# Adding the mixer's biases through an extra fp32 product on TensorE instead of GpSimd additions to h

## The chip, the cores and the metric

One core of a Trainium2 chip runs the whole kernel. The metric is the device time of one execution in microseconds; the median of the runs is compared. Engines: PE is TensorE, DVE is VectorE, ACT is ScalarE, POOL is GpSimd, SP is SyncE, which only issues DMAs here. Lnnn is a line of the kernel.

## What is computed

Eight images of 256 x 256 go through three stages: a three-level Haar wavelet tokenizer (L0_tok) with learned band weights, a state-space mixer (L0_attn), and a gated feed-forward with fake quantisation (L0_ffn). The change touches the mixer's output only:

```python
def _L0_attn_ref(x, A, Wb, bb, Wc, bc, Wd, bd, Wdelta, bdelta):
    delta = softplus(einsum('btc,ch->bth', x, Wdelta) + bdelta)
    ...
    h = exp(A_log_cum) * cumsum(B_shift, axis=1)
    out = einsum('bth,hc->btc', h, Wc) + bc + einsum('btc,cd->btd', x, Wd) + bd
    return out

h = _L0_tok_ref(x, ...)
h = h + _L0_attn_ref(_layernorm(h), ...)
h = h + _L0_ffn_ref(_layernorm(h), ...)
```

The two vectors `bc` and `bd` (256 numbers each) are added to every row of the residual `h`.

## The kernel before

The images are handled in two halves of four images. Each half is laid over 128 partitions with R = 8 rows of C = 256 floats in each partition, so `h[:, half]` is 128 x 8 x 256. The order of the work is written out by hand for every engine, and semaphores join the engines; nothing is reordered by a scheduler.

Around the change the order is this. DVE synthesises `h` of a half (L1022, L1024), takes its moments (L1028), and ACT (L801) and DVE (L1043) normalise its rows into `xn`. PE transposes the rows (L422, `xn_transposed`), ACT brings them out of PSUM into `xnT` (L812, tile early), and PE makes the projections (L552). Projections give z for ACT's softplus (L821 to L825) and the state's input. DVE adds the step size (L1089), scans it (L1103), makes log decay (L1107) and state input (L1096); ACT makes the decays (L831, L832); DVE makes the state (L1113, L1114, L1117), which ends in `hT_ready`. PE's `mix_direct` (L568) multiplies `xnT` by `Wd` into four banks per half, each bank holding two rows (2 x 256 floats); `mix_state` (L580) adds `hT` times `Wc` to the same banks and signals `mix_done` once per bank. DVE's `add_mix` (L1125) adds a bank to `h`, takes its moments (L1028), and goes to the next one.

PE's order is: projections(0), mix_direct(0, three banks), four matmuls `keep_warm` on data of no use (L427), transposes of half 1's first four rows, mix_direct(0, last bank), transposes of half 1's other four rows, projections(1), mix_state(0), mix_direct(1), mix_state(1), the transposes of FFN weights (L422 from raw), then eleven `keep_warm` that wait for the first maximum of the second normalisation, and the transpose of the global maximum (from xtop). The FFN's first products (L624) follow the quantisation of the input (L1206, L1207).

The biases: SP loads both vectors to all 128 partitions (L338, 256 KB). POOL waits until DVE has the first half's moments and adds the two vectors (L399). When ACT and DVE have normalised a half and DVE has made its state (`hT_ready`), POOL adds the sum to `h`, two rows at a time, in four additions per half (L393), each of which signals `biased`. `add_mix` waits for `mix_done` and for `biased` of its pair of rows. Between the two halves' mixing, DVE also takes maxima of the FFN weights (L1068), their scales (L1073 to L1076), and clamps rounded weights (L1083).

Of the kernel before, what the change touches and what calls it, by code (L numbers as in the profile page):

```python
# [12 lines left out]
def build_tower(nc, x, dot_weights, mixer_weights, channel_params, row_params, gate_rows, up_rows, down_rows, out):  # L13
    fp32, bf16, i16 = mybir.dt.float32, mybir.dt.bfloat16, mybir.dt.int16
    ALU, ACT, AX = mybir.AluOpType, mybir.ActivationFunctionType, mybir.AxisListType

    P = 128
    IMAGES, T, C, _ = x.shape
    HALVES = 2
    B = IMAGES // HALVES  # L20
    S = P // B
    R = T // S
# [16 lines left out]
    with ExitStack() as ctx:  # L39
        def sb(name, shape, dt=fp32):  # L40
            return ctx.enter_context(nc.sbuf_tensor(name, shape, dt))

        def sem(name):
            return ctx.enter_context(nc.semaphore(name))
# [41 lines left out]
        ones = sb("ones", [P, P])  # L86
# [15 lines left out]
        wc_t = mixer_w[:, 2 * CH * HID + CH * C:]  # L102
        cols = sb("cols", [P, 5])
        bias10 = sb("bias10", [1, NW])
        bias_rows = sb("bias_rows", [P, 2 * C])
        wg_f = raw.take([P, TILES, C])
        wu_f = raw.take([P, TILES, C])
        wdn_f = raw.take([P, CH, TILES * P])
# [19 lines left out]
        h = rec[0]  # L128
# [74 lines left out]
        def own(half, k):  # L203
            return bank[OWN[half] + k]
# [34 lines left out]
        delta_ready, bbar_ready = sem("delta_ready"), sem("bbar_ready")  # L239
        alog_ready, edn_ready, eup_ready, hT_ready = sem("alog_ready"), sem("edn_ready"), sem("eup_ready"), sem("hT_ready")  # L240
        mix_done, mix_added = sem("mix_done"), sem("mix_added")
        bias_in, biased = sem("bias_in"), sem("biased")
        own_ready, mask_ready = sem("own_ready"), sem("mask_ready")
        acol_parts, acol_ready = sem("acol_parts"), sem("acol_ready")
        winv_ready, wi_ready, wq_ready = sem("winv_ready"), sem("wi_ready"), sem("wq_ready")
# [83 lines left out]
        @block.sync  # L329
        def _(sp_eng):  # L330
            xv = x.rearrange("(h b) (s r) c o -> h (b s) r (c o)", h=HALVES, s=S)
            for n, rows in enumerate(FIRST_LOADS):
                if n % 2 == 0:
                    sp_eng.dma_start(xt[:, 0, rows, :], xv[0][:, rows, :]).then_inc(x_in[n], 16)
            sp_eng.dma_start(wT[:, :], dot_weights).then_inc(wT_in, 16)
            sp_eng.dma_start(xt[:, 1, :, :], xv[1]).then_inc(x_in[-1], 16)
            sp_eng.dma_start(bias10[:, :], row_params[0:1, 2 * C:2 * C + NW]).then_inc(rows_sem, 16)
            sp_eng.dma_start(bias_rows[:, :], row_params[0, 0:2 * C].partition_broadcast(P)).then_inc(bias_in, 16)  # L338
            sp_eng.dma_start(cols[:, :], channel_params).then_inc(col_in, 16)
            sp_eng.dma_start(wg_f[:, :, :], gate_rows).then_inc(gate_in, 16)  # L340
            sp_eng.dma_start(wu_f[:, :, :], up_rows).then_inc(up_in, 16)
            sp_eng.dma_start(wdn_f[:, :, :], down_rows).then_inc(down_in, 16)
            sp_eng.dma_start(mixer_w[:, :], mixer_weights).then_inc(mixer_in, 16)
            ov = out.rearrange("(h b) (s q r) c -> h q (b s) (r c)", h=HALVES, s=S, r=2)
            on_dve = 0
            for n in range(NPAIR):
                for cut in ((slice(0, 2 * C),) if n < NPAIR - 1 else (slice(0, C), slice(C, 2 * C))):
                    if n in POOL_PAIRS:
                        sp_eng.wait_ge(res_ready, POOL_PAIRS.index(n) + 1)
                    else:  # L350
                        on_dve += 1
                        sp_eng.wait_ge(dve_res_ready, on_dve)
                    sp_eng.dma_start(ov[n // (R // 2)][n % (R // 2)][:, cut], res[:, n, cut]).then_inc(stored, 16)
            sp_eng.wait_ge(stored, 16 * (NPAIR + 1))


        @block.gpsimd
        def _(pool):
            seq = Steps(pool, pool_seq)
            seq.mark(nc.gpsimd.memset(ident[:, :], 0.0))  # L360
            seq.link(nc.gpsimd.memset(ones[:, :], 1.0))
            nc.gpsimd.affine_select(out=ident[:, :], in_=ident[:, :], compare_op=ALU.not_equal, fill=1.0, base=0,
                                    pattern=[[-1, P]], channel_multiplier=1).then_inc(ident_ready, 1)

            seq.link(nc.gpsimd.affine_select(out=same_image[:, :], in_=ones[:, :], compare_op=ALU.is_ge, fill=0.0,
                                             base=0, pattern=[[-S, B], [0, S]], channel_multiplier=1))
            nc.gpsimd.affine_select(out=same_image[:, :], in_=same_image[:, :], compare_op=ALU.is_ge, fill=0.0,
                                    base=S - 1, pattern=[[S, B], [0, S]], channel_multiplier=-1).then_inc(pool_seq, 1)
            seq.n += 1

            seq.link(nc.gpsimd.memset(own_strip[:, :], 0.0))
            for b in range(B):
                step = nc.gpsimd.affine_select(out=own_strip[:, :], in_=own_strip[:, :], compare_op=ALU.not_equal, fill=1.0,
                                               base=-S * b, pattern=[[-1, S]], channel_multiplier=1)
                if b == B - 1:
                    step.then_inc(own_ready, 1)
                else:
                    seq.link(step)
            for k, scale in enumerate((0.25, 0.0625, 0.015625, 0.015625)):
                seq.mark(nc.gpsimd.memset(level_scale[:, k:k + 1], scale))  # L380
            seq.mark(nc.gpsimd.memset(wabs[:, 2, CH:TILES], 1.0))
            seq.link(nc.gpsimd.memset(restart[:, :], 1.0))
            seq.link(nc.gpsimd.memset(restart[:, 0:PAIR:T], 0.0))
            for half in range(HALVES):
                seq.link(nc.gpsimd.memset(edn[:, half, 0:PAIR:T], 1.0))
            nc.gpsimd.memset(eps[:, :], EPS).then_inc(consts, 1)

            def add_bias(half):

                pool.wait_ge(hT_ready, half + 1)  # L390
                for n in range(R // 2):
                    rows = h[:, half, 2 * n:2 * n + 2, :]
                    nc.gpsimd.tensor_tensor(rows, rows, bias.unsqueeze(1).to_broadcast([P, 2, C]),  # L393
                                            ALU.add).then_inc(biased, 1)

            pool.wait_ge(bias_in, 16)
            pool.wait_ge(stats_ready, 1)
            bias = bias_rows[:, 0:C]
            seq.link(nc.gpsimd.tensor_tensor(bias, bias, bias_rows[:, C:2 * C], ALU.add))  # L399
            for half in range(HALVES):  # L400
                pool.wait_ge(xn_ready, XN_FIRST[half] + ACT_ROWS[half])
                pool.wait_ge(xn_late_ready, LATE_FIRST[half] + R - ACT_ROWS[half])
                add_bias(half)


            for m, u in enumerate(POOL_UNITS):
                pool.wait_ge(silu_ready, u + 1)
                pool.wait_ge(up_out, m + 1)
                nc.gpsimd.tensor_tensor(act[:, u, :], up_s[:, m % UPS, :], silu[:, u % SIL, :],  # L409
                                        ALU.mult).then_inc(pool_act_ready, 1)  # L410
            for n in POOL_PAIRS:
                half, g = divmod(n, R // 2)
                pool.wait_ge(scaled_ready, POOL_PAIRS.index(n) + 1)
                nc.gpsimd.tensor_tensor(res[:, n, :], scaled[:, n % 4, :],  # L414
                                        h[:, half, 2 * g:2 * g + 2, :].rearrange("p r c -> p (r c)"),
                                        ALU.add).then_inc(res_ready, 1)
# [3 lines left out]
        def _(pe):  # L420
# [138 lines left out]
            def mix_direct(half, banks):  # L559

                for n in banks:
                    if n == 2:
                        pe.wait_ge(relu_ready, half + 1)
                    if n == 3:
                        pe.wait_ge(bbar_ready, half + 1)
                    for i in range(2):
                        for c in range(CH):
                            nc.tensor.matmul(own(half, MIX[n])[:, i * C:(i + 1) * C], xnT[:, half, c, (2 * n + i) * P:(2 * n + i + 1) * P],  # L568
                                             wd_t[:, c, :], start=(i == 0 and c == 0), stop=False,
                                             skip_group_check=True)  # L570

            def mix_state(half, banks):
# [349 lines left out]
        def _(dve):  # L922
# [196 lines left out]
            def add_mix(half, pairs):  # L1119

                for n in pairs:
                    dve.wait_ge(mix_done, half * R // 2 + n + 1)
                    dve.wait_ge(biased, half * R // 2 + n + 1)
                    rows = h[:, half, 2 * n:2 * n + 2, :].rearrange("p r c -> p (r c)")
                    tt(rows, own(half, (2, 3, 0, 1)[n])[:, :], rows, ALU.add).then_inc(mix_added, 1)  # L1125
                    dve.wait_ge(mix_added, half * R // 2 + n + 1)
                    moments(1, half, n)
# [234 lines left out]
```

## Time and profile before

| what | value |
|---|---|
| median of 2 runs | 140.56 us (140.5 to 140.63) |
| the profiled execution's own time | 139.71 us |
| its span, first to last instruction | 137.6 us |
| mean granted TensorE clock in it | 0.940 of 2.4 GHz |
| busy DVE / PE / ACT / POOL | 122.7 / 109.2 / 79.0 / 32.5 us |

The span is the trace's time axis; 2.1 us of the execution's own time lie outside it. In a row of the timeline stand start, duration, engine, line, operation, what it writes and reads, the shapes, and in brackets how long the engine had idled and what ended that. An fp32 matmul shows as two records; rows of one kind are merged with a count. Durations of matmuls include the time that a result takes through the pipeline, so spacing between starts tells the rate.

### The profile page before, as it was taken

How to read it: one execution, taken by the hardware profiler on the slowest of the kernel's cores; microseconds unless marked ns; L12 is line 12 of the kernel's file. 1: busy time of each engine (PE TensorE's matmuls, PEld its weight loads, DVE VectorE, ACT ScalarE, POOL GpSimd, SP SyncE). 2: the span in 40 equal slices, each digit the busy share in tenths (PEclk: the TensorE clock that was granted, in tenths of full speed). 3: DMA queues.
4: the chain of work that ended last, by engine and by line, in shares of the span. 5: the costliest groups of instructions: out<-in, count | busy, mean ns of one | idle time of the engine just before them, and what ended most of it. 6: DMA issues, size and time to landing. Idle time of an engine off the chain costs nothing.

```text
span 137.6 us, 1919 instructions
## 1 busy us (share of the span) xinstructions
PE 109.2 (79%) x643; PEld 73.3 (53%) x649; DVE 122.7 (89%) x252; ACT 79.0 (57%) x150; POOL 32.5 (24%) x47
## 2 busy tenths in 40 slices
PE   0569979993999977999996086699999996996900
PEld 0558958992836846388885031355354362763500
DVE  0599989999999999999999998789898998999990
ACT  3204325313946099489618996469999973991000
POOL 6300000002000001920490000026674630025800
PEclk9999999999689999999999658689999999999995
DMA  3999930000000000000000000000000000002475
GB/s 92 360 419 340 420 132 2 0 0 0 0 0 2 5 0 0 0 0 0 0 5 0 2 0 0 0 0 0 0 0 5 0 2 0 0 5 76 152 207 175
DMA packets 3035, 8.26 MB, mean 60 GB/s; under 512 B 466, under 2 KB 722, under 8 KB 2898
## 3 DMA queue, kind: packets, MB, share of 16 engines
q1 hardware_dynamic: 2738, 7.62, 15.4%
q10 hardware_dynamic: 288, 0.52, 1.0%
q8 instruction: 5, 0.08, 0.2%
q14 instruction: 4, 0.03, 0.1%
HBM read 6.05 MB, written 2.10 MB: 59 GB/s over the span
## 4 chain that ended last, share of the span: by engine, by line
DVE 66%; issue 12%; PE 10%; ACT 6%; DMA 3%; POOL 1%; DVEq 0%; ACTq 0%; POOLq 0%
DVE stats L1028 4%; DVE middle L1251 4%; DVE h L1125 4%; DVE state_mem L1258 4%; DVE early L1015 4%; DVE wabs L1068 4%; DVE xmax L1131 3%; DVE amax L1222 3%; DVE early L1018 3%; PE bank L624 3%; DVE raw L1283 3%; PE bank L482 3%; DMA early<-in_x 3%; PE bank L422 3%; ACT raw L910 3%
## 5 line engine op out<-in xcount | busy, mean ns | idle before, releaser
L624 PE MATMUL bank<-state_mem,wqT 128*128 128x512 bf16 x78 | 19.4, 398 | 0.8 <-DVE state_mem L1212 0.5
L409 POOL TENSOR_TENSOR early<-raw,state_mem 128x512 f32<-128x512 f32 x10 | 12.8, 1277 | 26.4 <-ACT raw L910 26.4
L393 POOL TENSOR_TENSOR h<-h,bias_rows 128x512 f32<-128x512 f32 x8 | 10.1, 1291 | 28.7 <-DVE state_mem L1117 28.7
L903 ACT ACTIVATE state_mem<-bank,gscale 128x512 f32<-128x512 f32 x22 | 15.1, 751 | 2.5 <-PE bank L624 2.4
L427 PE MATMUL bank<-restart,ident 128*128 128x512 bf16 x35 | 11.4, 470 | 5.3 <-DVE xmax L1131 5.1
L637 PE MATMUL bank<-wqT,middle 128*128 128x256 bf16 (+1 forms) x96 | 12.8, 274 | 2.4 <-DVE middle L1251 2.4
L568 PE MATMUL bank<-mixer_w,early 128*128 128x256 f32 x64 | 14.5, 382 | 0.0
L1222 DVE TENSOR_REDUCE amax<-early 128x1 f32<-128x1024 f32 x11 | 13.2, 1210 | 0.3 <-POOL early L409 0.3
L624 PEld LDWEIGHTS bank<-state_mem,wqT 128*128 128x128 bf16 x80 | 7.6, 101 | 11.0 <-issue 2.2
L568 PEld LDWEIGHTS bank<-mixer_w,early 128*128 128x128 f32 x64 | 11.9, 190 | 2.6 <-issue 1.1
L801 ACT ACTIVATE early<-h,nmr,rstd 128x256 f32<-128x256 f32 x23 | 11.9, 587 | 1.6 <-DVE nmr L1036 1.6
L637 PEld LDWEIGHTS bank<-wqT,middle 128*128 128x128 bf16 (+1 forms) x96 | 8.3, 97 | 7.2 <-DVE middle L1251 3.8
L746 ACT ACTIVATE early<-bank 128x512 f32<-128x512 f32 x8 | 4.5, 598 | 12.1 <-PE bank L422 12.1
L1028 DVE BATCH_NORM_STATS2 stats<-h 128x6 f32<-128x512 f32 x16 | 10.6, 696 | 0.3
L918 ACT ACTIVATE raw<-early,ainv 128x512 int16<-128x512 f32 x14 | 8.7, 707 | 2.9 <-DVE ainv L1247 2.9
L1230 DVE SCALAR_TENSOR_TENSOR early<-bank,gscale,state_mem 128x512 f32<-128x512 f32 x12 | 8.9, 745 | 1.6 <-ACT state_mem L903 0.9
L427 PEld LDWEIGHTS bank<-restart,ident 128*128 128x128 bf16 x39 | 4.5, 118 | 9.8 <-DVE xmax L1131 4.9
L482 PE MATMUL bank<-wT,early 128*128 128x96 f32 x48 | 9.2, 352 | 0.0
L414 POOL TENSOR_TENSOR early<-state_mem,h 128x512 f32<-128x512 f32 x4 | 5.5, 1384 | 13.9 <-DVE state_mem L1258 13.9
L482 PEld LDWEIGHTS bank<-wT,early 128*128 128x128 f32 x48 | 8.0, 205 | 0.1
L665 PE MATMUL bank<-ident 128*128 128x128 f32 x20 | 4.1, 393 | 4.9 <-DMA early<-in_x 4.9
L552 PE MATMUL bank<-early,mixer_w 128*64 128x512 f32 x32 | 7.4, 601 | 0.7 <-ACT early L812 0.7
(150 smaller groups left out, 220.9 us busy)
## 6 DMA issues: line engine op xcount, KB each, us to landing
out<-early SPq DMA_DIRECT2D x7, 256.0 KB, 2.8
early<-in_x SPq DMA_DIRECT2D x1, 1024.0 KB, 9.0
wT<-in_dot_weights SPq DMA_DIRECT2D x1, 784.0 KB, 7.0
raw<-in_gate_rows SPq DMA_DIRECT2D x1, 768.0 KB, 11.1
raw<-in_up_rows SPq DMA_DIRECT2D x1, 768.0 KB, 12.3
raw<-in_down_rows SPq DMA_DIRECT2D x1, 768.0 KB, 13.5
early<-in_x ACTq DMA_DIRECT2D x2, 256.0 KB, 4.9
early<-in_x SPq DMA_DIRECT2D x2, 256.0 KB, 4.7
```

Of the source, the lines that this page charges most:

```text
L393: nc.gpsimd.tensor_tensor(rows, rows, bias.unsqueeze(1).to_broadcast([P, 2, C]), ALU.add).then_inc(biased, 1)
L409: nc.gpsimd.tensor_tensor(act[:, u, :], up_s[:, m % UPS, :], silu[:, u % SIL, :], ALU.mult).then_inc(pool_act_ready, 1)
L427: nc.tensor.matmul(into[:, :], ident16[:, :], restart[:, 0:PAIR // 2].bitcast(bf16), start=True, stop=True)
L482: nc.tensor.matmul(own(half, 0)[:, 0:3 * S], bandT[:, half, 4 * b + r, :], wT1[:, b, :, r::4], start=(m + r == 0), stop=(m == 2 and r == 3 ...
L568: nc.tensor.matmul(own(half, MIX[n])[:, i * C:(i + 1) * C], xnT[:, half, c, (2 * n + i) * P:(2 * n + i + 1) * P], wd_t[:, c, :], start=(i ...
L624: last = nc.tensor.matmul(dst[:, :], w, xqT[:, k, c, :], start=(c == 0), stop=(c == CH - 1))
L637: return nc.tensor.matmul(down_bank(n, i)[:, i * C:(i + 1) * C], act_q[rows, unit_of[t, k], q * P:(q + 1) * P], wdT[rows, t, :], start=sta ...
L801: nc.scalar.activation(xn[:, half, r, :], h[:, half, r, :], ACT.Identity, bias=nmr[:, norm, half, r:r + 1], scale=rstd[:, norm, half, r:r ...
L903: nc.scalar.activation(silu[:, u % SIL, :], bank[2 * (u % 3)][:, :], ACT.Silu, scale=gscale[:, 0, t:t + 1]).then_inc(silu_ready, 1)
L1028: last = nc.vector.bn_stats(stats[:, norm, half, 2 * n:2 * n + 2, :].rearrange("p r k -> p (r k)"), h[:, half, 2 * n:2 * n + 2, :].rearran ...
L1222: nc.vector.tensor_reduce(amax[:, m:m + 1], act[:, 2 * m:2 * m + 2, :].rearrange("p a t -> p (a t)"), AX.X, ALU.max, apply_absolute_value= ...
L1230: stt(act[:, u, :], bank[2 * (u % 3) + 1][:, :], gscale[:, 1, t:t + 1], silu[:, u % SIL, :], ALU.mult, ALU.mult).then_inc(act_ready, 1)
```

## The change

The two vectors are loaded as one row (partition 0 only, 2 KB). POOL adds them as soon as they are there, twice, into `bias_row`, which is the sum side by side for two rows (1 x 512). POOL's eight additions to `h` and the semaphore `biased` are gone. In `mix_direct` every bank gets a product ahead of the others: the row of ones (1 x 128) times `bias_row` (1 x 512), fp32, which starts the accumulation group; the four products with `Wd` no longer start it. Before the first of these PE waits for `bias_ready`.

```diff
-        bias_rows = sb("bias_rows", [P, 2 * C])
+        bias_parts = sb("bias_parts", [1, 2 * C])
+        bias_row = sb("bias_row", [1, 2, C])
...
-            sp_eng.dma_start(bias_rows[:, :], row_params[0, 0:2 * C].partition_broadcast(P)).then_inc(bias_in, 16)
+            sp_eng.dma_start(bias_parts[:, :], row_params[0:1, 0:2 * C]).then_inc(bias_in, 16)
...
-            def add_bias(half):
-
-                pool.wait_ge(hT_ready, half + 1)
-                for n in range(R // 2):
-                    rows = h[:, half, 2 * n:2 * n + 2, :]
-                    nc.gpsimd.tensor_tensor(rows, rows, bias.unsqueeze(1).to_broadcast([P, 2, C]),
-                                            ALU.add).then_inc(biased, 1)
-
             pool.wait_ge(bias_in, 16)
-            pool.wait_ge(stats_ready, 1)
-            bias = bias_rows[:, 0:C]
-            seq.link(nc.gpsimd.tensor_tensor(bias, bias, bias_rows[:, C:2 * C], ALU.add))
-            for half in range(HALVES):
-                pool.wait_ge(xn_ready, XN_FIRST[half] + ACT_ROWS[half])
-                pool.wait_ge(xn_late_ready, LATE_FIRST[half] + R - ACT_ROWS[half])
-                add_bias(half)
-
+            for i in range(2):
+                nc.gpsimd.tensor_tensor(bias_row[:, i, :], bias_parts[:, 0:C], bias_parts[:, C:2 * C],
+                                        ALU.add).then_inc(bias_ready, 1)
...
+                    if half == 0 and n == 0:
+                        pe.wait_ge(bias_ready, 2)
+                    nc.tensor.matmul(own(half, MIX[n])[:, :], ones[0:1, :], bias_row[:, :, :].rearrange("p i c -> p (i c)"),
+                                     start=True, stop=False, skip_group_check=True)
                     for i in range(2):
                         for c in range(CH):
                             nc.tensor.matmul(own(half, MIX[n])[:, i * C:(i + 1) * C], xnT[:, half, c, (2 * n + i) * P:(2 * n + i + 1) * P],
-                                             wd_t[:, c, :], start=(i == 0 and c == 0), stop=False,
+                                             wd_t[:, c, :], start=False, stop=False,
                                              skip_group_check=True)
...
-                    dve.wait_ge(biased, half * R // 2 + n + 1)
```

PE's queue from the first projections to the second state products, before. L552 is a projection, L568 mix_direct, L427 keep_warm, L422 a transpose, L580 mix_state:

```order
L552 MATMUL bank<-early,mixer_w 64x512 x8
L568 MATMUL bank<-mixer_w,early 128x256 x12
L427 MATMUL bank<-restart,ident 128x512 x4
L422 MATMUL bank<-ident,early 128x128 x8
L568 MATMUL bank<-mixer_w,early 128x256 x4
L422 MATMUL bank<-ident,early 128x128 x8
L552 MATMUL bank<-early,mixer_w 64x512 x8
L580 MATMUL bank<-mixer_w,state_mem 64x256 x16
L568 MATMUL bank<-mixer_w,early 128x256 x16
L580 MATMUL bank<-mixer_w,state_mem 64x256 x16
```

The last bank of half 0 and the start of half 1 in the changed kernel, where L556 is the new product, L560 mix_direct, L410 a transpose, L540 a projection and L572 mix_state:

```order
L415 MATMUL bank<-restart,ident 128x512 x4
L410 MATMUL bank<-ident,early 128x128 x8
L556 MATMUL bank<-bias_row,ones 128x512
L560 MATMUL bank<-mixer_w,early 128x256 x4
L410 MATMUL bank<-ident,early 128x128 x8
L540 MATMUL bank<-early,mixer_w 64x512 x8
L572 MATMUL bank<-mixer_w,state_mem 64x256 x16
L556 MATMUL bank<-bias_row,ones 128x512
L560 MATMUL bank<-mixer_w,early 128x256 x4
```

Nothing has changed place on PE; one product of 512 columns stands ahead of each bank's four of 256: three before the keep_warm of half 0, one between the two groups of transposes, four in half 1.

POOL's queue before, from its last set-up work on. L399 adds the two vectors, L393 adds to `h`, L409 and L414 belong to the FFN:

```order
L386 MEMSET eps 128x1
L399 TENSOR_TENSOR bias_rows<-bias_rows 128x256
L393 TENSOR_TENSOR h<-h,bias_rows 128x512 x8
L409 TENSOR_TENSOR early<-raw,state_mem 128x512 x10
L414 TENSOR_TENSOR early<-state_mem,h 128x512 x4
```

And the same stretch of POOL's queue in the changed kernel:

```order
L387 MEMSET eps 128x1
L391 TENSOR_TENSOR bias_row<-bias_parts 1x256 x2
L397 TENSOR_TENSOR early<-raw,state_mem 128x512 x10
L402 TENSOR_TENSOR early<-state_mem,h 128x512 x4
```

The eight additions are gone, and the one addition of vectors has become two on one partition, which wait for nothing but their DMA.

## Rows read from the trace of the kernel before

**Rows 1.** The page: busy time, and the chain's shares by engine.

```profile
PE 109.2 (79%) x643; PEld 73.3 (53%) x649; DVE 122.7 (89%) x252; ACT 79.0 (57%) x150; POOL 32.5 (24%) x47
DVE 66%; issue 12%; PE 10%; ACT 6%; DMA 3%; POOL 1%; DVEq 0%; ACTq 0%; POOLq 0%
```

**Rows 2.** Timeline, 42 to 60 us: half 0's mixing and half 1's transposes.

```profile
42.83 5.45 PE L568 MATMUL bank<-mixer_w,early 128*128 128x256 f32 x24
...
48.33 0.81 PE L427 MATMUL bank<-restart,ident 128*128 128x512 bf16 x3
...
51.48 1.89 PE L568 MATMUL bank<-mixer_w,early 128*128 128x256 f32 x8
...
52.75 2.18 ACT L812 ACTIVATE early<-bank 128x512 f32<-128x512 f32 x4
...
53.21 1.04 PE L422 MATMUL bank<-ident,early 128*128 128x128 f32 x8
...
54.98 3.70 PE L552 MATMUL bank<-early,mixer_w 128*64 128x512 f32 x16 [0.74 <-ACT early L812]
...
56.98 0.69 ACT L821 ACTIVATE state_mem<-bank,cols 128x512 f32<-128x512 f32 x1 [2.05 <-PE bank L552]
...
58.80 0.63 ACT L825 ACTIVATE state_mem<-state_mem 128x512 f32<-128x512 f32 x1
...
59.94 0.69 DVE L1089 TENSOR_TENSOR state_mem<-state_mem 128x512 f32<-128x512 f32 x1
```

**Rows 3.** Timeline, 62 to 73 us: half 1's mixing, and VectorE's clamps.

```profile
62.28 7.17 PE L568 MATMUL bank<-mixer_w,early 128*128 128x256 f32 x32
...
66.90 0.55 DVE L1083 TENSOR_SCALAR raw<-raw 128x1536 bf16<-128x1536 int16 x1
67.15 5.11 POOL L393 TENSOR_TENSOR h<-h,bias_rows 128x512 f32<-128x512 f32 x4 [7.76 <-DVE state_mem L1117]
...
69.38 3.73 PE L580 MATMUL bank<-mixer_w,state_mem 64*64 64x256 f32 x32
...
71.36 1.32 DVE L1083 TENSOR_SCALAR raw<-raw 128x1536 bf16<-128x1536 int16 x1
...
72.68 0.68 DVE L1125 TENSOR_TENSOR h<-bank,h 128x512 f32<-128x512 f32 x1
```

**Rows 4.** Timeline of PE from 19.4 us: short and 512-column fp32 products.

```profile
19.20 0.38 PE L504 MATMUL bank<-bias,ones 1*128 1x10 f32 x2
19.51 1.62 PE L452 MATMUL bank<-middle,ident 128*128 128x512 f32 x4
20.97 0.61 PE L452 MATMUL bank<-middle,minus_ident 128*128 128x256 f32 x2
```

**Rows 5.** Timeline of DVE from 12.6 us: second half's analysis, and the L338 issue.

```profile
3.25 0.35 SPq L338 DMA_DIRECT2D bias_rows<-in_row_params  x1
...
DMA to landing us min/median/max: 9.6/9.6/9.6
...
13.21 1.23 DVE L960 TENSOR_TENSOR early<-early 128x1024 f32<-128x1024 f32 x1
...
17.75 0.49 DVE L977 TENSOR_TENSOR picked<-bank,strip_mask 128x320 f32<-128x320 f32 x1 [0.71 <-PE bank L493]
...
L399 POOL TENSOR_TENSOR bias_rows<-bias_rows x1: 725/725/725, 32.8 to 32.8; 128x256 f32<-128x256 f32 x1
```

**Rows 6.** PE, 79 to 91 us, and windows (busy PE, PEld, DVE, ACT, POOL; PEclk; DMA).

```profile
79.65 4.20 PE L427 MATMUL bank<-restart,ident 128*128 128x512 bf16 x10 [5.08 <-DVE xmax L1131]
...
87.84 3.08 PE L624 MATMUL bank<-state_mem,wqT 128*128 128x512 bf16 x8 [0.52 <-DVE state_mem L1212]
...
76.00:77.00 1.00, 0.00 (x0) 0.00 (x0) 0.96 (x3) 1.00 (x3) 0.00 (x0) 0.81 0.00 0
...
87.00:88.00 1.00, 0.48 (x5) 0.18 (x3) 0.64 (x2) 0.57 (x1) 0.00 (x0) 0.50 0.00 0
...
90.00:91.00 1.00, 1.00 (x9) 0.53 (x8) 1.00 (x2) 0.47 (x1) 0.00 (x0) 0.87 0.00 0
```

More of the change, by code:

```diff
@@ L241, in build_tower @@
         mix_done, mix_added = sem("mix_done"), sem("mix_added")
-        bias_in, biased = sem("bias_in"), sem("biased")
+        bias_in, bias_ready = sem("bias_in"), sem("bias_ready")
         own_ready, mask_ready = sem("own_ready"), sem("mask_ready")
```

## The prediction

> **What bounds the kernel now.** I read the page first. VectorE is busy for 122.7 of 137.6 us and carries 66% of the chain of waits, TensorE 10%, GpSimd 1% [rows 1]. So GpSimd's additions are worth something only where VectorE waits for them or is disturbed by them, and work added to TensorE costs something only where TensorE becomes later than VectorE's own queue. The table of waits settles the first point: among VectorE's waits there is none for the additions L393. They run from 67.15 to 72.26 us in half 1, and VectorE takes up that half's mixing at 72.68, when the fourth addition is already done [rows 3]. The second point I read from the timeline in two stretches, 42 to 60 us and 62 to 73 us, looking on TensorE for gaps that could take the new products in, and on VectorE for how long after TensorE it comes.
>
> **Removed: GpSimd's additions and VectorE's wait for them.** As a wait they are worth nothing, as shown. But they disturb one instruction. The clamp L1083 takes 0.55 us at 66.90, before GpSimd starts, and 1.32 us at 71.36, with GpSimd adding until 72.26 [rows 3]. Same shape, 0.77 us more: it looks blocked until the addition is through. After the change this is 0.55 us, and VectorE would be free at 71.9. The Trainium skill, page "SBUF — State Buffer", section "Who interferes with whom", has it as an exclusive lock: a VectorE operation in a two-port mode and a GpSimd operation exclude each other for a whole instruction. By that rule the clamp waits for GpSimd's end and needs some 0.4 us of its own, and the trace agrees. Of the 0.77 us only as much reaches the end as VectorE doesn't then wait for TensorE, which is the next part.
>
> **Added: eight fp32 products of 512 columns on TensorE.** The price of one: in half 1 sixteen products of 256 columns go from 62.28 to 69.38, when the next kind starts, 0.444 us each [rows 3]. A product of 512 columns is twice that, 0.89 us. From above: one of 512 and one of 256 columns (two records each) go from 19.51 to 20.97 [rows 4], so the first costs at most 1.46 - 0.44 = 1.02. From below: a product that also has one row of weights, but 10 columns, goes from 19.20 to 19.51, 0.31 us [rows 4]. I take 0.89, since the new ones differ from the sixteen in the number of input rows and columns, and the 512 columns are what they have in common with the dear row.
>
> Half 0. Three products come in front of the keep_warm matmuls: 3 x 0.89 = 2.67 us. TensorE has room there: keep_warm ends at 49.14 and the fourth bank starts at 51.48, and between lie only eight transposes, which take 1.04 us when nothing holds them up (the group at 53.21) [rows 2]. So 2.34 - 1.04 = 1.30 us is idle time, in which it waits for ACT's rows, and 1.37 us are left over. The fourth product adds 0.89: the second group of transposes ends 2.26 us later. ACT's four copies are done at 54.93, 0.545 us each, so that the last starts at 54.38 against transposes that end at 54.25: 0.13 us of cover [rows 2]. The projections of half 1 start 2.1 us later than 54.98.
>
> What this does on VectorE: softplus ends at 58.80 + 0.63 = 59.43 now [rows 2], and would at 61.5. VectorE wants it at 59.94 and stands behind it 1.5 us; queued behind that wait are its scan, the state input, half 0's mix additions and the state of half 1. All of it comes 1.5 us later, the second clamp ends at 72.68 + 1.5 - 0.77 = 73.4.
>
> Half 1. From the projections on TensorE has no gap: it goes from 54.98 to the end of mix_state at 73.11 with projections, state products, sixteen products, state products [rows 2, 3]. Four new products lie in it, 3.56 us. With the 2.1 us from half 0, the second mix_state starts 5.66 us later, at 75.0. Its first bank is ready after a quarter of 3.73 us, now at 70.3 plus some 0.1 of pipeline, then at 76.1. VectorE took that bank at 72.68 because its own queue brought it there; TensorE had a lead of 2.3 us. So the lead is used up, VectorE waits from 73.4 to 76.1, and is 2.1 + 3.56 - 2.3 = 3.4 us later than before. The other banks come every 0.93 us and VectorE needs about 1.3 for each, so it waits only once. The clamp's saved 0.77 us lies within this wait and is worth nothing. What follows on VectorE to the global maximum is a queue of its own, so the 3.4 us stay.
>
> **Moved and shrunk: the load and GpSimd's addition of the vectors.** The DMA falls from 256 to 2 KB; nothing waits for its queue before 40 us but small loads, so I cost that at nothing. PE's new wait for bias_ready is met long before 42 us. But GpSimd now adds as soon as the load is there: issued at 3.25 and landing 9.6 us later [rows 5], some 12.9 us, perhaps a little before, and it adds twice, where one addition with 256 elements to a partition took 0.725 us [rows 5]. VectorE is then at additions with both operands in SBUF (L960 at 13.21). The lower bound is 0, if they don't meet in any resource. The upper one: both additions hold VectorE up, 1.45 us, less the 0.71 us that VectorE waits for TensorE at 17.75 [rows 5], 0.75 us. I take 0.2, since GpSimd's start may as well fall behind a VectorE instruction and cost it nothing. The same page and section of the Trainium skill speaks against the change here: a VectorE operation with two SBUF inputs excludes a GpSimd operation that reads SBUF, whichever starts first keeps the lock. By it the sum would be up to 0.55 us more than mine, without it 0.2 less; no row shown here has such a pair of operations side by side.
>
> **Sum.** 3.4 + 0.2 = 3.6 us later. The profiled execution took 139.71 us, which would be 143.3. It lies 0.85 under the median of the runs; on the median of 140.56 the time is 144.2 us, 2.6% more. What a measurement of this kernel can tell from no change is about 2%, or 2.8 us.
>
> **Rivals.**
>
> B, the clock gives part of it back. TensorE idles from 74.6 to 79.65, its granted clock falls from 2.4 to 1.2 GHz in the microsecond after 76, ten keep_warm take 4.20 us, and it is low again at 87 and in part of the microsecond after 90 [rows 6]. The first eight FFN products go from 87.84 with 385 ns for each, on the chain's path. In the changed kernel TensorE ends its mixing and weight transposes about 5.5 us later, and VectorE only 3.4 to 3.6, so the idle time falls from 5 to some 3 us. If the clock then stays high until the FFN, the stretch from 87.84 to about 90.3 that ran at half the clock takes half the time, 1.2 us less: 143.0. For it: the first fall came within 2 us of idling. Against it: for that very reason 3 us of idling may be as bad, keep_warm at full clock is shorter and leaves a longer gap behind it, and before the FFN's first products there are gaps in any case.
>
> C, dearer: a product costs 1.02 (8 x 0.13 = 1.0 more) and the early additions block VectorE fully (0.55 more). 145.8 us. For it is the row at 19.51; against it, that stretch includes the start behind short products.
>
> D, the other side: a product with one input row is cheap. At 0.31 us each, three (0.93) vanish in the 1.30 us of idle time, the fourth adds 0.31 - 0.13 = 0.18, half 1 adds 1.24, together 1.4, less than TensorE's lead of 2.3. The softplus is then in time, the clamp's 0.77 us are freed, and VectorE takes the bank at 71.9: 139.8 us, not slower. It decides at the price of a product: 8 x price - 1.30 - 0.13 - 2.3 = 0 gives 0.47 us; under that TensorE stays ahead. For it: only one of 128 input rows is in use. Against it: the time of the rows at 19.51 and 20.97 follows the columns. The Trainium skill, "TensorE: Matmul & The Clock Gate", section "Why this matters for your kernels", says a single matmul of few input rows takes the time of a full one and that the gain comes from running several in distinct row groups at once; here the neighbours use all rows, so by that rule D fails. No run so far shows a pair of that kind.
>
> **Chances.** Forecast 0.68 (its own range 143.2 to 145.0), B 0.15, C 0.09, D 0.08. Of the forecast's, 0.63 lies above 143.4 us, with C's that is 0.72 slower; B, the low edge of the forecast and half of D make 0.25 the same; the rest of D, with some luck at the clock, 0.03 faster. The range that leaves out no more than 2 in 10 goes from 142.3 (beyond B) to 145.8 (C).
>
> **What would show it.** New products 0.89 us apart from their followers; projections of half 1 near 57.1; mix_state of half 1 near 75; VectorE's L1089 waiting for ACT about 1.5 us; the first addition of half 1 waiting for TensorE, some 2.7 us, at about 76.1; both clamps 0.55 us. It is wrong if VectorE does not wait for TensorE before that addition, if projections of half 1 start on time, or if FFN products from about 91 us run at 2.4 GHz.

## The result, and the profile after

| what | before | changed |
|---|---|---|
| median of the comparison | 140.53 us (10 runs, 139.37 to 141.6) | 147.54 us (11 runs, 144.98 to 148.84) |
| ratio, with its 95% interval | | 1.041 (1.035 to 1.046) |
| the profiled execution's own time, its span | 139.71, 137.6 us | 147.48, 145.3 us |

The change makes the kernel 4.1% slower, 5.7 us (5.0 to 6.4); the forecast was 3.6 us, 144.2 us with a range up to 145.8, too little. The ratio compares only the runs within 1.5% of the fastest of their kernel, so that it is smaller than the ratio of the medians, and the profiled execution of the changed kernel, at 147.48 us, is not among them.

Line numbers have moved: L540 are the projections (before L552), L556 the new products, L560 mix_direct (L568), L572 mix_state (L580), L1116 the mix additions (L1125), L1075 the clamps (L1083), L410 transposes (L422), L415 keep_warm (L427). First the page, busy time and the chain by engine, as in [rows 1]:

```profile
PE 119.1 (82%) x659; PEld 77.0 (53%) x665; DVE 122.9 (85%) x252; ACT 79.6 (55%) x150; POOL 23.5 (16%) x40
DVE 45%; PE 35%; issue 7%; ACT 6%; DMA 3%; POOL 1%; ACTq 0%; DVEq 0%; POOLq 0%
PE bank L560 11%; PE bank L556 6%; PE bank L540 5%; PE bank L410 5%; DVE middle L1242 4%; DVE stats L1020 4%; DVE state_mem L1249 4%; PE bank L572 3%; DVE xmax L1122 3%; DVE middle L931 3%; PE bank L616 3%; DVE amax L1213 3%; DVE raw L1274 3%; DMA early<-in_x 3%; ACT raw L902 3%
```

TensorE's share of the chain has gone from 10% to 35%, VectorE's from 66% to 45%, while VectorE's busy time is the same. VectorE waits instead; two lines of its waits, which the table of before did not have at all:

```profile
DVE h L1116 <- PE bank L572: 3.6, 1, 3.6
DVE state_mem L1081 <- ACT state_mem L817: 3.2, 1, 3.2
```

The timeline shows both places, to be held against [rows 2, 3]:

```profile
40.47 3.70 PE L540 MATMUL bank<-early,mixer_w 128*64 128x512 f32 x16
...
59.42 3.71 PE L540 MATMUL bank<-early,mixer_w 128*64 128x512 f32 x16 [0.74 <-ACT early L804]
...
63.91 0.69 DVE L1081 TENSOR_TENSOR state_mem<-state_mem 128x512 f32<-128x512 f32 x1 [3.16 <-ACT state_mem L817]
...
75.33 0.54 DVE L1075 TENSOR_SCALAR raw<-raw 128x1536 bf16<-128x1536 int16 x1
...
78.62 3.73 PE L572 MATMUL bank<-mixer_w,state_mem 64*64 64x256 f32 x32
...
79.81 0.69 DVE L1116 TENSOR_TENSOR h<-bank,h 128x512 f32<-128x512 f32 x1 [3.63 <-PE bank L572]
```

The projections of half 1 start at 59.42 instead of 54.98, mix_state of half 1 at 78.62 instead of 69.38, VectorE's first addition of half 1 at 79.81 instead of 72.68. Of each of these differences 1.28 us were there before the mixing began, as half 0's projections start at 40.47 and stood here before:

```profile
39.19 3.70 PE L552 MATMUL bank<-early,mixer_w 128*64 128x512 f32 x16
```

Both clamps take 0.55 us now, and the gain lies in front of a wait of 3.63 us. The price of a product is in the spacing of TensorE's starts:

```profile
66.72 1.12 PE L556 MATMUL bank<-bias_row,ones 1*128 1x512 f32 x2
67.77 1.99 PE L560 MATMUL bank<-mixer_w,early 128*128 128x256 f32 x8
69.70 1.12 PE L556 MATMUL bank<-bias_row,ones 1*128 1x512 f32 x2
```

A bank takes 69.70 - 66.72 = 2.98 us, against 7.10 / 4 = 1.78 before [rows 3]: 1.20 us for a product, not 0.89. And a part of it is not in the product's own time: from 67.77 the four products with Wd take 1.93 us. Before, four of them with nothing different beside them went from 51.48 to 53.21 [rows 2], 1.73 us. The weight loads of the same stretch tell more:

```profile
66.72 0.29 PEld L556 LDWEIGHTS bank<-bias_row,ones 1*128 1x128 f32 x2 [0.33 <-issue]
67.77 1.59 PEld L560 LDWEIGHTS bank<-mixer_w,early 128*128 128x128 f32 x8 [0.76 <-issue]
69.70 0.29 PEld L556 LDWEIGHTS bank<-bias_row,ones 1*128 1x128 f32 x2 [0.33 <-issue]
```

Each load for the next kind of product starts with the product itself, not under the one before it. ("issue" marks idle time for which the profile shows nothing that the engine waited for.)

### The profile page after: what moved, and what is told of

It is laid out like the page before. It is cut to its first block, busy times and chain, and to the rows that moved or that the text cites. A ratio compares the mean times of both kernels' runs of the same rounds, so it can differ in the third digit from the quotient of the medians.

```text
span 145.3 us, 1932 instructions
## 1 busy us (share of the span) xinstructions
PE 119.1 (82%) x659; PEld 77.0 (53%) x665; DVE 122.9 (85%) x252; ACT 79.6 (55%) x150; POOL 23.5 (16%) x40
## 4 chain that ended last, share of the span: by engine, by line
DVE 45%; PE 35%; issue 7%; ACT 6%; DMA 3%; POOL 1%; ACTq 0%; DVEq 0%; POOLq 0%
PE bank L560 11%; PE bank L556 6%; PE bank L540 5%; PE bank L410 5%; DVE middle L1242 4%; DVE stats L1020 4%; DVE state_mem L1249 4%; PE bank L572 3%; DVE xmax L1122 3%; DVE middle L931 3%; PE bank L616 3%; DVE amax L1213 3%; DVE raw L1274 3%; DMA early<-in_x 3%; ACT raw L902 3%
## 5 line engine op out<-in xcount | busy, mean ns | idle before, releaser
L560 PE MATMUL bank<-mixer_w,early 128*128 128x256 f32 x64 | 16.0, 392 | 0.0
L560 PEld LDWEIGHTS bank<-mixer_w,early 128*128 128x128 f32 x64 | 11.5, 189 | 7.3 <-issue 6.1
L415 PE MATMUL bank<-restart,ident 128*128 128x512 bf16 x35 | 10.3, 429 | 3.3 <-DVE xmax L1122 2.8
L556 PE MATMUL bank<-bias_row,ones 1*128 1x512 f32 x16 | 9.0, 640 | 0.0
L657 PE MATMUL bank<-ident 128*128 128x128 f32 x20 | 4.6, 428 | 4.8 <-DMA early<-in_x 4.8
L1116 DVE TENSOR_TENSOR h<-bank,h 128x512 f32<-128x512 f32 x8 | 5.4, 678 | 3.6 <-PE bank L572 3.6
L540 PE MATMUL bank<-early,mixer_w 128*64 128x512 f32 x32 | 7.4, 601 | 0.7 <-ACT early L804 0.7
```

What stands on the lines that cost most here:

```text
L415: nc.tensor.matmul(into[:, :], ident16[:, :], restart[:, 0:PAIR // 2].bitcast(bf16), start=True, stop=True)
L540: last = nc.tensor.matmul(own(half, k)[pair * HID:(pair + 1) * HID, :], w[:, c, :], xnT[:, half, c, :].rearrange("p (r q) -> p r q", r=R)[ ...
L556: nc.tensor.matmul(own(half, MIX[n])[:, :], ones[0:1, :], bias_row[:, :, :].rearrange("p i c -> p (i c)"), start=True, stop=False, skip_gr ...
```

## The experiments

Theory S: where the number of input rows changes between neighbours, the weights are not loaded ahead, and that costs time twice a bank. Rival W: a 512-column fp32 product that opens a bank is dear by itself. Rival K: the time at which TensorE's clock fell made the forecast miss, and nothing else.

**128 rows in place of one** (e1_full_rows).

```diff
-            sp_eng.dma_start(bias_parts[:, :], row_params[0:1, 0:2 * C])
+            sp_eng.dma_start(bias_parts[:, :], row_params[0, 0:2 * C].partition_broadcast(P))
...
-   nc.tensor.matmul(own(half, MIX[n])[:, :], ones[0:1, :], bias_row[...])
+   nc.tensor.matmul(own(half, MIX[n])[:, :], ident[:, :], bias_row[...])
```

> The product of the changed kernel uses one input row of the array; here it uses all 128: the identity times the bias sum, which is loaded to and added on all partitions. Columns, type and place stay. Theory S (the change of the number of input rows between neighbouring products costs time: the next weights are not loaded under the running product): a bank of mix_direct then takes 2.67 us instead of 2.97, mix_state of half 1 starts some 2.4 us earlier after projections of half 0 than in the changed kernel (in all 8 x 0.3), and the ratio to before falls from 1.04 to about 1.025. Rival W (a 512-column fp32 product that opens a bank costs 1.2 us whatever its rows): a bank stays at 2.97 and the ratio at 1.04. Rival K (only the TensorE clock's phase made the forecast miss): a bank is the same and the ratio is 1.04 with the same spread.

Measured: 143.71 us, ratio 1.025 (1.015 to 1.035). TensorE and its loads in that kernel:

```profile
67.77 1.02 PE L556 MATMUL bank<-bias_row,ident 128*128 128x512 f32 x2
68.62 1.89 PE L560 MATMUL bank<-mixer_w,early 128*128 128x256 f32 x8
70.35 1.02 PE L556 MATMUL bank<-bias_row,ident 128*128 128x512 f32 x2
...
70.14 0.41 PEld L556 LDWEIGHTS bank<-bias_row,ident 128*128 128x128 f32 x2
```

A bank takes 2.58 us (less than the 2.67 expected), the product 0.85, the four behind it 1.73, and the load for the product at 70.35 starts at 70.14, under its predecessor. With one row the product takes 70.75 - 69.70 = 1.05 us and the four behind it 1.93. So 0.20 us is lost at each of a bank's two changes. W falls, as columns, type, bank and place were the same, and K with it, as the bank itself has become shorter at the same granted clock, 1.00 from 66 to 76 us in both profiles.

**Two products of one row** (e3_two_products).

```diff
-   nc.tensor.matmul(own(half, MIX[n])[:, :], ones[0:1, :], bias_row[...], start=True, ...)
+   for part in range(2):
+       nc.tensor.matmul(own(half, MIX[n])..., ones[0:1, :],
+                        bias_parts[0:1, part * C:(part + 1) * C].unsqueeze(1).to_broadcast([1, 2, C]),
+                        start=(part == 0), ...)
```

> Each bank gets two products with one input row, one for each vector, in place of one for their sum. Theory S: the extra time is paid where the number of rows changes, so the second product of a pair costs its columns alone, 0.87 to 0.89 us: a bank takes 3.85 us, 8 x 0.88 = 7 us more than the changed kernel, ratio about 1.09. Rival W: every one of them costs 1.19 us: a bank takes 4.16, 9.5 us more, ratio about 1.108.

Measured: 154.15 us, ratio 1.103 (1.093 to 1.114). The ratio leans to W and leaves S's 1.09 just outside its interval; the trace decides for S:

```profile
69.89 1.98 PE L557 MATMUL bank<-bias_parts,ones 1*128 1x512 f32 x4
71.80 1.99 PE L562 MATMUL bank<-mixer_w,early 128*128 128x256 f32 x8
73.72 1.98 PE L557 MATMUL bank<-bias_parts,ones 1*128 1x512 f32 x4
```

A bank takes 3.83 us, 0.85 more than with one product: the second costs its columns alone. What the ratio has above 1.09 is not explained by TensorE's banks. In this profile 1.0 us of it lies ahead of the mixing: half 0's projections start at 40.20 instead of 39.19, with the granted clock at half from 33 us on; in the profile before it was full until 35.7. From there to the first addition of half 1 it takes 46.21 us instead of 33.49, which by itself is a ratio of 1.09.

**65 and 64 rows** (e6_65_rows, e7_64_rows). The weights are zero but for row 0; only the number of rows named to the array differs.

```diff
+            first_row = sb("first_row", [P, P])      # row 0 ones, the rest zeros
-   ones[0:1, :], bias_row[...]
+   first_row[0:ROWS, :], bias_row[0:ROWS, ...]      # ROWS = 65, then 64
```

> The bias product of the changed kernel, with 65 input rows in place of one (the weights' rows 1 to 64 are zero). If any difference in the number of rows between neighbours costs the 0.39 us a bank, a bank of mix_direct stays at 2.97 us. If it is the part of the array that the product occupies, and 65 rows occupy the whole as 128 do, a bank falls to about 2.6 us as with 128 rows.

> The same with 64 input rows, half of the array. If the occupied part decides, a bank is back at about 2.97 us, as with one row. If only very few rows are dear, it is 2.6.

Measured, one run of each: 144.88 and 149.15 us. With 65 rows, and then with 64:

```profile
68.46 1.02 PE L560 MATMUL bank<-bias_row,first_row 65*128 65x512 f32 x2
69.32 1.89 PE L564 MATMUL bank<-mixer_w,early 128*128 128x256 f32 x8
71.05 1.02 PE L560 MATMUL bank<-bias_row,first_row 65*128 65x512 f32 x2
```

```profile
71.12 1.12 PE L560 MATMUL bank<-bias_row,first_row 64*128 64x512 f32 x2
72.17 1.99 PE L564 MATMUL bank<-mixer_w,early 128*128 128x256 f32 x8
74.09 1.12 PE L560 MATMUL bank<-bias_row,first_row 64*128 64x512 f32 x2
```

2.59 us for a bank with 65 rows, 2.97 with 64. So it isn't any difference in rows that costs: 65 beside 128 is free, 64 beside 128 costs the same 0.39 us as one. That fits an array that changes the way in which it is divided; nothing in the kernel asks for this by name. The Trainium skill, page "TensorEngine Tiling (Array Packing)", section "Key Properties", says that changing the tiling mode, not just the tile, drains TensorE; its section "Tiling Modes" has rows of 32 and 64 as such modes. These traces agree that a change costs time, 0.20 us for each here; of the drain they show only that the next weights are not loaded before their product starts. Row counts other than 1, 64, 65 and 128 were not measured.

**No bias at all** (e2_no_bias).

```diff
-   nc.tensor.matmul(own(half, MIX[n])[:, :], ones[0:1, :], bias_row[...], start=True, ...)
-   if half == 0 and n == 0: pe.wait_ge(bias_ready, 2)
+   # the first product with Wd starts the bank again: start=(i == 0 and c == 0)
```

> Leaves the biases out of the output: neither GpSimd's additions to h nor the product on TensorE. All theories that put the loss on TensorE's products expect the time of before or a little less: the clamp that took 1.32 us takes 0.55, so up to 0.77 us less, 0.995 to 1.0 of before. A rival that puts the loss on the earlier load or GpSimd's earlier additions of the vectors expects that loss to stay: over 1.005.

This kernel leaves the biases out of its output; the load and the early additions of the vectors stay. Measured: 139.63 us, ratio 0.995 (0.990 to 0.999). The load and GpSimd's early additions cost nothing that shows; without GpSimd's additions to h the kernel gains some 0.8 us (0.2 to 1.4).

**One half at a time** (e10_half0_only, e11_half1_only). GpSimd adds to h in the other half, as before; the vectors and their sum stand on all partitions for that.

```diff
+                    if half == ON_PE:
                         nc.tensor.matmul(own(half, MIX[n])[:, :], ones[0:1, :], bias_row[...], start=True, ...)
+                    # DVE waits for biased and GpSimd adds where half != ON_PE
```

> The products stand in half 0 alone; half 1 gets its bias from GpSimd's additions as before. With 1.20 us for a product and its two changes: 3.6 us, less 1.3 of idle time, plus 1.2 and less 0.1 of cover on ScalarE, so that the projections of half 1 start 3.4 us late. VectorE waits for the softplus about 2.9 us, and that stays to the end: TensorE's first bank of half 1 (73.8) is then still ahead of VectorE (75.6). Time of before plus 2.9, ratio 1.018 to 1.024. A rival that sees the loss only in half 1's products expects 1.00.

> The products stand in half 1 alone; half 0 gets its bias from GpSimd. TensorE's mix_state of half 1 comes 4.8 us later, of which its lead of 2.3 us over VectorE takes a part: VectorE is 2.5 us later, ratio 1.016 to 1.022. If each half simply cost its 4.8 us, it would be 1.034. The two halves alone then add up to 5.4 us or a little less than both together.

Measured: 143.05 us, ratio 1.019 (1.009 to 1.028), and 144.28 us, ratio 1.030 (1.022 to 1.037). With half 0 alone VectorE waits here and nowhere else in the mixing:

```profile
DVE state_mem L1092 <- ACT state_mem L828: 2.7, 1, 2.7
```

2.9 had been expected. With half 1 alone it waits once for TensorE:

```profile
DVE h L1129 <- PE bank L583: 3.2, 1, 3.2
...
76.03 0.69 DVE L1129 TENSOR_TENSOR h<-bank,h 128x512 f32<-128x512 f32 x1 [3.15 <-PE bank L583]
```

Its addition is 3.35 us later than before (72.68), of which 0.66 was there earlier: L1092, the step size, starts at 60.60 instead of 59.94. The rest, 2.7, is 4.8 less TensorE's lead of 2.1. That each half costs by itself is shown; the ratio 1.030 is above its expectation of at most 1.022, and I can account for it in the one profile only (0.66 ahead of half 1's mixing and 0.4 at the FFN's first products, both with a low clock), not in the runs. The two ratios add up to 4.8%, where both halves together cost 4.1%; they had been expected to stay a little under that. The intervals allow either.

**The clamp moved** (e5_clamp_later), on the kernel before.

```diff
-            clamp_weights(1)
             centre(1, 0)
-            add_mix(1, range(R // 2))
+            add_mix(1, (0,))
+            clamp_weights(1)
+            add_mix(1, range(1, R // 2))
```

> The kernel before with one step moved on VectorE: the second clamp stands behind the first mix addition of half 1 instead of ahead of it, when GpSimd's additions are through. Theory (the clamp was held up by GpSimd for 0.77 us on the chain): the clamp takes 0.55 us, the time falls by up to 0.77 us, ratio 0.994 to 0.998. Rival (the long record hides nothing on the chain): 1.000.

Measured: 140.39 us, ratio 0.998 (0.991 to 1.005): not to be told from no change. VectorE from the state's end on:

```profile
71.89 0.23 DVE L1036 SCALAR_TENSOR_TENSOR nmr<-stats,rstd 128x8 f32<-128x8 f32 x1 [0.62 <-ACT rstd L796]
72.05 0.68 DVE L1125 TENSOR_TENSOR h<-bank,h 128x512 f32<-128x512 f32 x1
72.76 0.71 DVE L1028 BATCH_NORM_STATS2 stats<-h 128x6 f32<-128x512 f32 x1
73.38 0.55 DVE L1083 TENSOR_SCALAR raw<-raw 128x1536 bf16<-128x1536 int16 x1
```

The clamp is at 0.55 us, as the theory had it, but in its old place it had covered a wait for ScalarE's rstd, which now shows as 0.62 us. Saved time and new wait all but cancel.

**The clock held up** (e8_warm_gap), on the changed kernel.

```diff
             coarse_dots(1)
+            keep_warm(8, own(0, 3))
             logits(1)
```

> The changed kernel with eight more keep_warm matmuls in TensorE's gap at 31 us, ahead of the logits of half 1. In its profile the clock fell to half in that gap and was low until 40 us, and the projections of half 0 started 1.3 us later than in the profile before. Theory (the fall of the clock is a matter of when it comes, and TensorE on the chain makes it count): the clock stays up, the projections start near 39.2 or before, the spread of the runs shrinks and the ratio to before is 1.03 to 1.036. Rival (this stretch costs the changed kernel nothing on the whole): 1.04.

In the changed kernel's profile the granted clock was at half, 1.2 GHz, in the microsecond below, the 0.50 in its line; in the profile before it was full there (columns as in [rows 6]):

```profile
34.00:35.00 1.00, 0.71 (x3) 0.71 (x5) 1.00 (x5) 1.00 (x3) 0.00 (x0) 0.50 0.00 0
```

Measured: 145.22 us (143.52 to 147.74), ratio 1.034 (1.025 to 1.043). In the profile the projections of half 0 start at 38.47, 2.0 us before the changed kernel's:

```profile
30.91 1.89 PE L415 MATMUL bank<-restart,ident 128*128 128x512 bf16 x8
...
38.47 1.09 PE L540 MATMUL bank<-early,mixer_w 128*64 128x512 f32 x4 [0.90 <-ACT early L805]
```

In this profile the granted clock is full in every microsecond from 29 to 41. The gain in place is shown in the one profile; over all it can't be told from the changed kernel (the intervals overlap), and the spread did not shrink.

**A cheap product** (e4_bf16_pair, and the same kernel again as e12_pair_again). The sum is rounded to two bf16 parts, the second of which holds what the first leaves over, and GpSimd makes them behind VectorE's first moments of h, so that the early additions are gone too.

```diff
+   # GpSimd, once: bias_pair rows 0..31 = bf16(sum), rows 32..63 = bf16(sum - bf16(sum)), rest 0
-   nc.tensor.matmul(own(half, MIX[n])[:, :], ones[0:1, :], bias_row[...], start=True, ...)
+   nc.tensor.matmul(own(half, MIX[n])..., pick_rows[:, :],     # bf16, rows 0 and 32 ones
+                    bias_pair[:, :].unsqueeze(1).to_broadcast([P, 2, C]), start=True, ...)
```

> The bias sum is split into two bf16 parts in different partitions (the rest is zero) and enters by one bf16 product of 128 input rows and 512 columns a bank. A bf16 product of this shape took 0.213 us at full clock, and there is no change of rows: 8 x 0.22 = 1.8 us on TensorE. Theory S with the sums of the prediction: three of them vanish in half 0's 1.3 us of idle time, 0.2 + 0.9 us remain of a lead of 2.3, VectorE doesn't wait, and the clamp is free of GpSimd: 0.77 us less than before at best, ratio 0.994 to 1.002. If the lead of TensorE were no cover, 1.1 us would be lost: ratio 1.008.

> The bf16 pair of the first set again, to narrow its interval (0.989 to 1.002). TensorE stays ahead of VectorE, and 0.3 to 0.77 us are gained by the free clamp: ratio 0.994 to 0.998. If the first set only had luck with its runs: 1.000.

Measured: 139.83 us, ratio 0.995 (0.989 to 1.002), then 139.67 us, ratio 0.990 (0.983 to 0.997). The second interval is no narrower than the first, and the medians of the second comparison are only 0.5% apart, so that the size of the gain stays open. TensorE in the first:

```profile
64.85 0.38 PE L565 MATMUL bank<-bias_pair,pick_rows 128*128 128x512 bf16 x1
65.06 1.89 PE L570 MATMUL bank<-mixer_w,early 128*128 128x256 f32 x8
66.79 0.38 PE L565 MATMUL bank<-bias_pair,pick_rows 128*128 128x512 bf16 x1
```

A bank takes 1.94 us, the product 0.21. VectorE has no wait for TensorE in the mixing. So moving the bias to TensorE costs nothing where the product is small enough for TensorE's lead.

**Both together** (e9_pair_warm_gap): the pair, and the eight keep_warm.

> The bf16 pair with the eight keep_warm in TensorE's gap at 31 us. In the run with the pair VectorE waited 0.5 us for ScalarE's scaling near 38 us, which came late because the transposes ran at half the clock. If the clock holds there, up to 0.5 us less: ratio 0.990 to 0.996. If the fall comes in another place instead, no difference to the pair alone.

Measured: 138.13 us (137.27 to 139.2), ratio 0.986 (0.980 to 0.992). It is faster than the kernel before by 1.4% and than the changed one by some 5% (0.986 against 1.041); against the pair alone, 0.983 to 0.997, the intervals overlap, so that a gain from the keep_warm is not shown.

## Why the prediction was wrong

The direction and the places were right, the size was not, and the range missed it. Step by step:

- **The price of a product** is the step that failed: "A product of 512 columns is twice that, 0.89 us". The columns do cost nearly that, 0.85 (e1, e3). What the term put at nothing is the difference in rows: two changes of the array's division at 0.20 us each, one of which slows the products that were there. It measured 1.20 us, eight times 0.31 = 2.5 us more. (It isn't 0.85 + 2 x 0.20 = 1.25, because the 7.10 us of before already held one change, at their end: 4 x 1.20 = 4 x 0.85 + 7 x 0.20.) The upper bound of 1.02 came from a product of 128 rows behind one of a single row [rows 4]: 1.46 us is 0.85 + 0.43 + 0.18, so that it held one change, where the new kind has two. The rows of before had the price as well: four products took 1.73 us with their like behind them [rows 2] and 7.10 / 4 = 1.78 with a change at the end [rows 3], 0.18 us in all. And its trace did show such changes: the loads of L580, whose products use 64 x 64 of the array, and of L568 behind them each stand with idle time that nothing releases.

```profile
58.62 3.33 PEld L580 LDWEIGHTS bank<-mixer_w,state_mem 64*64 64x64 f32 x32 [0.81 <-issue]
62.28 0.73 PEld L568 LDWEIGHTS bank<-mixer_w,early 128*128 128x128 f32 x4 [0.33 <-issue]
```

- **What half 0 absorbs**: forecast 1.43 us (1.30 idle, 0.13 of cover). From one group of projections to the next it takes 59.42 - 40.47 = 18.95 us, 15.79 before: 3.16 more, of 4.80. So 1.64 were absorbed; the step was right, and its size a little low.
- **TensorE's lead in half 1**: forecast 2.3. VectorE's addition comes 1.19 us after mix_state's start when it waits; before, it could have come at 70.57 and came at 72.68, 2.1 us.
- **The sum** with 1.20: 3.16 + 4.80 - 2.1 = 5.9 us, against 5.7 (5.0 to 6.4) measured. In the two profiles the stretch from half 0's projections to that addition grew from 33.49 to 39.34 us, 5.85. With 0.89 the sum was 3.4. The kernel with 128 rows, to which the forecast's price belongs, measured 3.4 us (2.0 to 4.8).
- **GpSimd's additions**: no wait was removed, and the clamp's 0.77 us lies in front of a wait in the changed kernel. Both as forecast.
- **The early additions**: forecast 0.2, bounds 0 and 0.75. They cost nothing at the end, but they do block VectorE:

```profile
10.42 1.87 POOL L391 TENSOR_TENSOR bias_row<-bias_parts 1x256 f32<-1x256 f32 x2 [5.35 <-DMA bias_parts<-in_row_params]
...
10.75 0.95 DVE L926 TENSOR_TENSOR early<-middle 128x256 f32<-128x256 f32 x1
11.74 1.31 DVE L931 TENSOR_TENSOR middle<-early 128x128 f32<-128x128 f32 x4
14.01 1.23 DVE L952 TENSOR_TENSOR early<-early 128x1024 f32<-128x1024 f32 x1
...
17.76 0.48 DVE L969 TENSOR_TENSOR picked<-bank,strip_mask 128x320 f32<-128x320 f32 x1
```

  VectorE's L952 comes at 14.01 instead of 13.21, 0.8 us late, and the step that had waited 0.71 us for TensorE starts at 17.76 instead of 17.75 [rows 5]. L926 took 0.95 us beside GpSimd's additions and 0.42 without them. This agrees with what the prediction took from the Trainium skill, page "SBUF — State Buffer", section "Who interferes with whom": additions with two SBUF operands on both engines exclude each other. All of it was covered by the wait for TensorE. The load landed before 10.4, not at 12.9.
- **Rival B**, the clock: TensorE's idle time before the keep_warm did shrink, 2.8 us instead of 5.1, and ten of them took 2.32 us instead of 4.20. But the gap behind them grew to 2.38 us, the granted clock fell at its end, between 91.2 and 91.4, and the first eight FFN products took 3.26 us at half of it, against 3.08 before [rows 6]. Nothing came back.

```profile
86.62 2.32 PE L415 MATMUL bank<-restart,ident 128*128 128x512 bf16 x10 [2.82 <-DVE xmax L1122]
...
91.32 0.47 PE L410 MATMUL bank<-ident,xtop 128*128 128x128 f32 x1 [2.38 <-DVE xtop L1183]
...
95.38 3.26 PE L616 MATMUL bank<-state_mem,wqT 128*128 128x512 bf16 x8 [0.52 <-DVE state_mem L1203]
```

- **Rival C** had the right sign with the wrong cause; **D** needed a product under 0.47 us, which one of one row is not and the bf16 product is. What the prediction took from the Trainium skill against D, that a product of few rows takes the time of a full one, holds here for the columns (0.85 us both); the whole price was 1.20 us against a full product's 0.85.
- In the one profile 1.3 us of the 7.1 at the first addition lie ahead of the mixing, where the granted clock fell 2 us earlier, near 33.3 us instead of 35.7. That is behind the changed load and the early additions, but these alone don't do it: the kernel without biases has them too, and its projections of half 0 start at 38.84. Why the clock fell earlier stays open, and so does whether the other runs share it; the sum reaches the 5.7 without it.

## What to carry to other kernels

Before small-K products are put between full ones on TensorE, look in the trace at the weight loads beside products of another size: in these traces a load that idles with "issue" and starts together with its product, between products of different sizes, marks a change that costs 0.20 us, and a small product between full ones has one on either side. Filling the rows with zeros to beyond 64 removed that here; the columns have to be paid for all the same, and a cheaper type makes them cheaper (0.21 us instead of 0.85). And where an engine leads another by 2 us, eight products of 0.2 us fit under it and eight of 1.2 do not: sum the price over all of them before asking which one shows.

## What had not been expected

65 input rows beside 128 cost nothing, 64 cost 0.39 us a bank. The cost is split, 0.20 us at the small product and 0.20 at the full ones behind it. GpSimd's two additions of 256 elements in one partition took 1.87 us against VectorE's work, where one of 256 on all partitions had taken 0.725 with none such [rows 5]. And single runs of one kernel spread by up to 4 us; the granted clock falls at different times in the profiles, but that this makes the spread isn't shown. Differences of 0.5% stay undecided here.
